# Adding a low-rank adapter to a layer's weights on VectorE instead of TensorE

## The chip, the cores and the metric

The kernel runs on the 8 cores of one Trainium2 chip. Each core works on one image of the batch of 8, with the same program and its own copy of all weights, and the cores exchange nothing. The metric is the device time of the slowest core in microseconds; lower is better. Times of one kernel are given as the median of several runs.

## What is computed

Two attention layers over an image of 32 x 32 positions and 192 channels, with 12 heads of 16 channels and relative position terms for rows and columns. Each layer takes a group norm of x, attends, projects and adds the result to x. Layer 1 has in addition a low-rank adapter of rank 4 on its q, k and v weights:

```
x = x + L0(_gn(x), ...)
x = x + L1(_gn(x), ...)

def lora(A, Bm):                      # A: 4 x 192, Bm: 192 x 4
    d = x_flat @ A.T @ Bm.T * SCALING # SCALING = 1/4
q = qkv[0] + lora(lora_q_A, lora_q_B) # k and v likewise
attn = q * SCALE @ k.T + rel_h + rel_w
out = softmax(attn) @ v
return out @ proj_w.T + proj_b
```

Since (x W) + (x A' B') / 4 = x (W + A' B' / 4), the kernel adds A' B' / 4 to the weights of layer 1 once, before they are used.

## The kernel before

A core keeps its image in `t.x` (96 partitions x 2 chunks x 1,024 positions, all in 32-bit floats). A layer has a prologue (statistics, normalisation, the q, k and v products, relative position terms, the operands of the first pairs laid out) and then the attention loop. Every engine runs its own program: `tensor_layer`, `scalar_layer`, `vector_layer`, `pool_layer` and, for the loads of SyncE's queue, `sync_layer`. They meet in semaphores only.

The attention loop goes over 6 pairs of heads (p = 0 to 5), with 8 steps each (s = 0 to 7, one block of 128 keys). A step has four score products (`score_unit`, L564), two exponentials of 128 x 1,024 on ScalarE (L725) and eight value products (`values`, L574) that gather in the accumulator `t.acc[p % 2]`. TensorE computes the scores of step n + 1 (`ahead`) before the values of step n. It issues in order.

The operands of a pair stand in `t.q[p % 2]` and `t.k[p % 2]`. For pairs 2 to 5 they come from DRAM scratch: once the values of pair p - 1 are finished, SyncE issues the loads for pair p + 1 (`place_stored`, with `place_q` L399, `place_k` L406, the columns at L423 and `place_rows` L414): 8 loads with 1,792 KB in all. The two loads of `place_rows` write 8 partitions each. Their semaphore is `S.operands[p % 2]`. TensorE waits for it before the first scores of the pair. VectorE waits for it too, and then makes three copies of q (`spread`, L837); TensorE needs the first of them at step 2 of the pair, the second at step 4, the third at step 6.

VectorE's order in the loop is written out by hand in `vector_layer`. For each p it runs: `spread(p + 1)`, `normalise(p)` (L843 to L862, after the last values of pair p; TensorE waits for it before the values of pair p + 2, since these take the same accumulator) and `check_range` (L762, L763). At p = 1 of layer 0 the hook `weights` runs ahead of `spread(2)`. It holds `second_weights`: `add_adapters`, `scale_weights`, `split_weights`, `set_tables`, all for layer 1.

GpSimd (POOL) stores the operands of the later pairs to the scratch in DRAM (`pool_layer`: scratch_h, then scratch_w, scratch_q from `t.q_both`, scratch_k, 1 MB each store), and right after these stores issues the loads of layer 1's weights (`load_weights`, L317 to L323): `w` 432 KB, `qk_bias`, `v_bias`, `lora_a` 9 KB, `lora_b` 9 KB, `table_rows` 63 KB.

The adapter: TensorE makes the products of A and B for q, k and v in three groups (`lora_products`, L336), each of two matmuls with 4 rows in use and 192 columns (the trace counts four instructions for the two). The hooks of `tensor_layer` put them before the values of the steps (1, 4), (1, 5) and (1, 6). They write to `t.acc[0]`, so a wait at (2, 0) holds the values of pair 2 until VectorE has taken them. VectorE adds each group to `t.w` with two `scalar_tensor_tensor` (L348), reading PSUM.

Of the kernel before, what the change touches and what calls it, by code (L numbers as in the profile page):

```python
# [28 lines left out]
LORA_SCALE = 1.0 / 4  # L29
# [97 lines left out]
class WeightSemaphores:  # L127


    def __init__(self, nc, tag):  # L130
# [6 lines left out]
        self.lora_done = sem("lora_done")  # L137
# [96 lines left out]
class Tiles:  # L234


    def __init__(self, nc, ctx):
# [11 lines left out]
        self.lora_a = sb("lora_a", [4, 3, C])  # L249
        self.lora_b = sb("lora_b", [4, 3, C])  # L250
# [49 lines left out]
        self.k_both = self.late[:]  # L300
        self.heads = self.late[:, 0:NC2]
# [13 lines left out]
def load_weights(eng, t, io, W):  # L315
# [10 lines left out]
def weight_loads(io):  # L326
    return 16 * (5 if "lora_a" in io else 3)


def lora_products(nc, pe, t, io, W, j):  # L330

    pe.wait_ge(W.w_loaded, weight_loads(io))
    if j:
        pe.wait_ge(W.lora_added, NC2 * j)
    for c in range(NC2):
        last = nc.tensor.matmul(t.acc[0][0:CH, C * c:C * (c + 1)], t.lora_a[:, j, CH * c:CH * (c + 1)], t.lora_b[:, j, :],  # L336
                                start=True, stop=True)
    last.then_inc(W.lora_done, 1)


def add_adapters(nc, dve, t, io, W):

    dve.wait_ge(W.w_loaded, weight_loads(io))
    for j in range(3):
        dve.wait_ge(W.lora_done, j + 1)
        for c in range(NC2):
            dst = t.w[:, c, C * j:C * (j + 1)]
            nc.vector.scalar_tensor_tensor(dst, t.acc[0][0:CH, C * c:C * (c + 1)], LORA_SCALE, dst, ALU.mult, ALU.add  # L348
                                           ).then_inc(W.lora_added, 1)
    dve.wait_ge(W.lora_added, 3 * NC2)  # L350
# [125 lines left out]
def tensor_layer(nc, pe, t, S, W, proj_w, G, exact, clock, hooks):  # L476
# [175 lines left out]
    for n in range(STEPS):  # L652
# [10 lines left out]
        if (p, s) in hooks:  # L663
            hooks[p, s]()
# [101 lines left out]
def vector_layer(nc, dve, t, S, W, proj_b, G, layer, exact, hooks, x_loaded=None, x_moved=None):  # L766
# [113 lines left out]
    for p in range(PAIRS):  # L880
# [19 lines left out]
        if p + 1 < PAIRS:  # L900
            spread(p + 1)
        normalise(p)
# [51 lines left out]
def pool_program(nc, block, t, G, S, W, io, shared, scratch, used, own):  # L954
# [4 lines left out]
    def _(pool):  # L959
# [17 lines left out]
        pool.wait_ge(S[0].spread, VARIANTS - 1)  # L977
        load_weights(pool, t, io[1], W[1])
# [15 lines left out]
def other_programs(nc, block, t, G, fast, renewed, io, shared, scratch, out):  # L994
# [29 lines left out]
    def _(pe):  # L1024
        def adapters(j):
# [166 lines left out]
```

## Time and profile before

| | us |
|---|---|
| median of 3 runs | 328.46 |
| lowest and highest | 328.14, 330.72 |
| profiled execution | 328.98 |
| its span on the slowest core | 327.2 |
| spans of the eight cores | 323.4 to 327.2 |

The span runs from the first to the last instruction of the slowest core; the device time of the same execution has 1.8 us more around it. In the profile PE is TensorE (PEld its weight loads), ACT ScalarE, DVE VectorE, POOL GpSimd, and SPq the DMA queue of SyncE. L12 is line 12 of the kernel. All times in it are in us from the start of the span, unless marked ns. Layer 0's loop runs from about 51 to 160, layer 1's from about 207 to 312.

### The profile page before, as it was taken

The numbers are of one execution on the slowest core, as the hardware profiler recorded it, in microseconds if no ns is written. First come the engines' busy times: TensorE is split into PE (matmuls) and PEld (weight loads), VectorE is DVE, ScalarE is ACT, GpSimd is POOL, SyncE is SP. The second block draws the span as 40 slices with busy tenths as digits, with TensorE's granted clock in tenths as the row PEclk, the third lists the DMA queues.
The fourth block names the chain that finished last, engine by engine and source line by source line (L and its number), as shares of the span: only waits on it lengthen the run. The fifth ranks groups of instructions, "written<-read, shape, count | busy, mean of one in ns | idle before, by whom it ended". The sixth has DMA issues, their size and how long they took to land.

```text
span 327.2 us, 4349 instructions; the slowest of 8 cores (323.4 to 327.2 us)
## 1 busy us (share of the span) xinstructions
PE 300.3 (92%) x1665; PEld 154.9 (47%) x1665; DVE 175.5 (54%) x333; ACT 235.9 (72%) x273; POOL 35.4 (11%) x45
## 2 busy tenths in 40 slices
PE   2699967999999999999999996699999999999992
PEld 1589953344433344343358996333344343334420
DVE  1799644064394909291469964433455464728070
ACT  1278524889699999999428852499999989999911
POOL 5307206200000000000000720400000000000000
PEclk9999995999999999999999999699999999999997
DMA  6409898977154553500000989792717171720003
GB/s 157 95 23 135 209 339 227 293 207 188 35 109 117 101 126 80 144 2 1 0 3 0 148 193 372 198 367 95 178 31 185 38 187 40 171 55 2 0 0 104
DMA packets 12635, 40.52 MB, mean 124 GB/s; under 512 B 2664, under 2 KB 3544, under 8 KB 11584
## 3 DMA queue, kind: packets, MB, share of 16 engines
q1 hardware_dynamic: 9216, 24.14, 34.9%
q0 software_dynamic: 3120, 15.44, 14.0%
q10 hardware_dynamic: 272, 0.60, 0.7%
q8 instruction: 14, 0.23, 0.3%
q14 instruction: 13, 0.11, 0.1%
HBM read 18.41 MB, written 15.47 MB: 104 GB/s over the span
## 4 chain that ended last, share of the span: by engine, by line
PE 84%; DMA 8%; DVE 3%; SPq 1%; ACT 1%; issue 1%
PE scores L564 34%; PE acc L574 29%; PE scores L546 7%; DMA q<-split 6%; PE scores L511 5%; DMA v_bias<-in_L_v_bias 3%; PE scores L482 2%; PE acc L546 2%; PE scores L581 2%; DVE late L862 1%; PE acc L581 1%; PE acc L336 1%; DVE recips L850 1%; PE acc L640 1%; SPq L916 1%
## 5 line engine op out<-in xcount | busy, mean ns | idle before, releaser
L725 ACT ACTIVATE probs_ring<-scores 128x1024 f32<-128x1024 f32 x192 | 185.8, 1023 | 37.9 <-PE scores L564 37.8
L564 PE MATMUL scores<-q,k 128*128 128x512 f32 x384 | 117.6, 430 | 10.7 <-DMA q<-split 10.7
L564 PEld LDWEIGHTS scores<-q,k 128*128 128x128 f32 x384 | 67.0, 194 | 98.3 <-issue 46.4
L574 PE MATMUL acc<-probs_ring,v 128*32 128x512 f32 x768 | 102.8, 609 | 0.0
L837 DVE CAST q<-q 112x2048 fp32r<-112x2048 f32 x36 | 42.0, 1222 | 77.3 <-DMA q<-scratch_h 68.2
L862 DVE TENSOR_TENSOR late<-acc,inverses 32x512 f32<-32x512 f32 (+1 forms) x48 | 33.0, 687 | 1.5
L574 PEld LDWEIGHTS acc<-probs_ring,v 128*32 128x32 f32 x768 | 15.4, 108 | 36.7 <-issue 31.9
L460 POOL CAST q<-q_both 128x512 fp32r<-128x512 f32 x12 | 12.2, 1074 | 136.2 <-DVE q_both L813 136.2
L843 DVE STREAM_TRANSPOSE turned<-acc 128x512 f32<-128x512 f32 x12 | 8.6, 716 | 29.1 <-PE acc L574 28.9
L511 PE MATMUL scores<-split 96*128 96x512 f32 x72 | 18.7, 420 | 0.0
L482 PE MATMUL scores<-averages 96*96 96x192 f32 x48 | 12.2, 412 | 4.5 <-DMA averages<-in_averages 4.5
L511 PEld LDWEIGHTS scores<-split 96*128 96x128 f32 x72 | 14.5, 204 | 3.5 <-DVE split L802 0.4
L850 DVE RECIPROCAL recips<-turned 32x16 f32<-32x16 f32 x48 | 11.8, 245 | 1.5
L482 PEld LDWEIGHTS scores<-averages 96*96 96x96 f32 x48 | 9.3, 207 | 5.7 <-DMA averages<-in_averages 4.5
L735 ACT ACTIVATE x<-acc 96x512 f32<-96x512 f32 x2 | 1.2, 592 | 14.0 <-DVE stats L1076 7.5
L546 PE MATMUL scores<-q_both,table_h 128*128 128x96 f32 x96 | 11.0, 275 | 0.0
L546 PE MATMUL scores<-q,table_w 128*128 128x96 f32 x96 | 11.0, 275 | 0.0
L546 PEld LDWEIGHTS scores<-q,table_w 128*128 128x128 f32 x96 | 10.9, 192 | 0.0
L546 PEld LDWEIGHTS scores<-q_both,table_h 128*128 128x128 f32 x96 | 10.9, 192 | 0.0
L581 PE MATMUL scores<-late,proj_w 128*96 128x512 f32 (+1 forms) x24 | 10.4, 617 | 0.0
L683 ACT ACTIVATE std<-acc,eps 96x2 f32<-96x2 f32 x2 | 0.5, 258 | 13.2 <-PE acc L495 13.2
L695 ACT ACTIVATE q_both<-scores,qk_bias 64x512 fp32r<-64x512 f32 x12 | 8.2, 683 | 2.4 <-PE scores L511 2.2
(91 smaller groups left out, 211.5 us busy)
## 6 DMA issues: line engine op xcount, KB each, us to landing
scratch_h<-probs_ring POOLq DMA_DIRECT2D x6, 1024.0 KB, 10.2
q<-scratch_h SPq DMA_DIRECT2D x20, 256.0 KB
scratch_w<-split POOLq DMA_DIRECT2D x4, 1024.0 KB, 9.8
q<-scratch_w SPq DMA_DIRECT2D x8, 512.0 KB
k<-scratch_k SPq DMA_DIRECT2D x24, 128.0 KB
scratch_q<-q_both POOLq DMA_DIRECT2D x2, 1024.0 KB, 13.8
scratch_k<-late POOLq DMA_DIRECT2D x2, 1024.0 KB, 15.0
q<-scratch_q SPq DMA_DIRECT2D x8, 256.0 KB
```

The source lines that it names most:

```text
L460: nc.gpsimd.tensor_copy(turned, lines).then_inc(S.q_turned, 1)
L482: nc.tensor.matmul(t.banks[NC2 * NHALF - 1][0:CH, 0:2 * CH], t.averages[:, 0, :], t.averages[:].rearrange("p a c -> p (a c)"), start=True, ...
L511: last = nc.tensor.matmul(t.banks[u], (t.w_hi, t.w_lo)[w_part][:, c, bass.ts(tile, 128)], (t.x_hi, t.x_lo)[x_part][:, c, half(n)], start=( ...
L546: last = nc.tensor.matmul(dst, table, window(is_w, line), start=(i == 0), stop=(i == REL_LINES - 1), skip_group_check=True)
L564: last = nc.tensor.matmul(dst[:, half(n)], t.k[p % 2][:, e, bass.ts(s, 128)], t.q[p % 2][:, e, s // COLBLOCKS, half(n)], start=True, stop= ...
L574: last = nc.tensor.matmul(t.acc[p % 2][head_block(n, e), :], t.v[:, 2 * p + e, s, :], probs[:, e, half(n)], start=(s == 0), stop=(s == KTI ...
L581: return nc.tensor.matmul(dst, proj_w[rows, c, CH * oc:CH * (oc + 1)], t.heads[rows, c, queries], start=start, stop=stop)
L725: nc.scalar.activation(t.probs[n % P_RING][:, e, :], score_buffer(t, m)[:], ACT.Exp, bias=-SHIFT).then_inc(S.exp_done, 1)
L837: nc.vector.tensor_copy(t.q[p % 2][0:MAIN, :, v, :], t.q[p % 2][0:MAIN, :, 0, :].bitcast(F32)).then_inc(S.spread, 1)
L843: nc.vector.transpose(t.turned[:], acc[:]).then_inc(S.sums_turned, 1)
L850: nc.vector.reciprocal(t.recips[block, :], sums).then_inc(S.inverted, 1)
L862: nc.vector.tensor_tensor(t.heads[first:first + rows, chunk, half(n)], acc[block, :], t.inverses[block, :], ALU.mult).then_inc(S.behind_se ...
```

## The change

TensorE makes no adapter products any more, and the hooks of `tensor_layer` and the wait at (2, 0) are gone. VectorE adds the adapter as 4 rank-one updates to each of 6 blocks of 96 x 192 weights: 24 `scalar_tensor_tensor`, each of which multiplies a row of B (the same on all partitions) by a column of A (one number for each partition) and adds it to `t.w`. Before that one small instruction multiplies A by 1/4. Between the four ranks VectorE waits for its own earlier additions.

A now lies as 96 partitions x 24 numbers. B is loaded to 96 partitions, 2,304 numbers on each, by a DMA that reads one row of DRAM for every partition. It has no space of its own and goes into the first 96 partitions of `q_both`. So POOL waits, ahead of the loads of layer 1's weights, until scratch_q is stored and the operands of pair 1 have landed.

VectorE's order changes at p = 1 and p = 2 of layer 0: `spread(2)`, then the adapters, `normalise(1)`; `spread(3)`, then scaling, splitting and tables, `normalise(2)`.

```diff
-        self.lora_a = sb("lora_a", [4, 3, C])
-        self.lora_b = sb("lora_b", [4, 3, C])
+        self.lora_a = sb("lora_a", [CH, NC2 * 3 * RANK])
+        self.lora_b = self.q_both[0:CH].bitcast(F32).rearrange("p u n -> p (u n)")[:, 0:3 * RANK * C]
...
-        eng.dma_start(t.lora_a[:], io["lora_a"].rearrange("j r n -> r j n")).then_inc(W.w_loaded, 16)
-        eng.dma_start(t.lora_b[:], io["lora_b"].rearrange("j r n -> r j n")).then_inc(W.w_loaded, 16)
+        eng.dma_start(t.lora_a[:], io["lora_a"]).then_inc(W.w_loaded, 16)
+        eng.dma_start(t.lora_b, io["lora_b"].rearrange("(o n) -> o n", o=1).broadcast_to((CH, 3 * RANK * C))).then_inc(W.w_loaded, 16)
...
-def lora_products(nc, pe, t, io, W, j):
-
-    pe.wait_ge(W.w_loaded, weight_loads(io))
-    if j:
-        pe.wait_ge(W.lora_added, NC2 * j)
-    for c in range(NC2):
-        last = nc.tensor.matmul(t.acc[0][0:CH, C * c:C * (c + 1)], t.lora_a[:, j, CH * c:CH * (c + 1)], t.lora_b[:, j, :],
-                                start=True, stop=True)
-    last.then_inc(W.lora_done, 1)
...
 def add_adapters(nc, dve, t, io, W):
 
     dve.wait_ge(W.w_loaded, weight_loads(io))
-    for j in range(3):
-        dve.wait_ge(W.lora_done, j + 1)
-        for c in range(NC2):
-            dst = t.w[:, c, C * j:C * (j + 1)]
-            nc.vector.scalar_tensor_tensor(dst, t.acc[0][0:CH, C * c:C * (c + 1)], LORA_SCALE, dst, ALU.mult, ALU.add
-                                           ).then_inc(W.lora_added, 1)
-    dve.wait_ge(W.lora_added, 3 * NC2)
+    nc.vector.tensor_scalar(t.lora_a[:], t.lora_a[:], LORA_SCALE, None, ALU.mult).then_inc(W.lora_scaled, 1)
+    dve.wait_ge(W.lora_scaled, 1)
+    for r in range(RANK):
+        if r:
+            dve.wait_ge(W.lora_added, 3 * NC2 * r)
+        for j in range(3):
+            row = t.lora_b[:, C * (RANK * j + r):C * (RANK * j + r + 1)]
+            for c in range(NC2):
+                at = (c * 3 + j) * RANK + r
+                dst = t.w[:, c, C * j:C * (j + 1)]
+                nc.vector.scalar_tensor_tensor(dst, row, t.lora_a[:, at:at + 1], dst, ALU.mult, ALU.add).then_inc(W.lora_added, 1)
+    dve.wait_ge(W.lora_added, 3 * NC2 * RANK)
...
-        if (p, s) in hooks:
-            hooks[p, s]()
         pe.wait_ge(S.exp_done, 2 * n + 2)
         values(p, s, t.probs[n % P_RING])
...
-        elif p == 1:
-            if "weights" in hooks:
-                dve.wait_ge(S.w_stored, 32)
-                hooks["weights"]()
...
         if p + 1 < PAIRS:
             spread(p + 1)
+        if p == 1 and "adapters" in hooks:
+            hooks["adapters"]()
+        if p == 2 and "weights" in hooks:
+            dve.wait_ge(S.w_stored, 32)
+            hooks["weights"]()
         normalise(p)
...
         pool.wait_ge(S[0].spread, VARIANTS - 1)
+        pool.wait_ge(S[0].q_stored, 16)
+        pool.wait_ge(S[0].operands[1], 16 * operand_loads(1))
         load_weights(pool, t, io[1], W[1])
```

## Rows read from the trace of the kernel before

**Rows 1.** The page: busy time by engine, and the chain that ended last.
```profile
PE 300.3 (92%) x1665; PEld 154.9 (47%) x1665; DVE 175.5 (54%) x333; ACT 235.9 (72%) x273; POOL 35.4 (11%) x45
...
PE scores L564 34%; PE acc L574 29%; PE scores L546 7%; DMA q<-split 6%; PE scores L511 5%; DMA v_bias<-in_L_v_bias 3%; PE scores L482 2%; PE acc L546 2%; PE scores L581 2%; DVE late L862 1%; PE acc L581 1%; PE acc L336 1%; DVE recips L850 1%; PE acc L640 1%; SPq L916 1%
```

**Rows 2.** Timeline of TensorE in pair 1 (start, us, line, what).
```profile
79.30 1.06 PE L574 MATMUL acc<-probs_ring,v 128*32 128x512 f32 x8
...
81.42 0.89 PE L336 MATMUL acc<-lora_b,lora_a 4*96 4x192 f32 x4
82.23 1.07 PE L574 MATMUL acc<-probs_ring,v 128*32 128x512 f32 x8
...
88.12 1.06 PE L574 MATMUL acc<-probs_ring,v 128*32 128x512 f32 x8
89.12 1.19 PE L564 MATMUL scores<-q,k 128*128 128x512 f32 x4
90.24 1.07 PE L574 MATMUL acc<-probs_ring,v 128*32 128x512 f32 x8
```

**Rows 3.** Timeline of ScalarE there (in brackets: idle before, and what ended it).
```profile
84.06 1.94 ACT L725 ACTIVATE probs_ring<-scores 128x1024 f32<-128x1024 f32 x2 [1.00 <-PE scores L564]
```

**Rows 4.** Timeline of the SP queue: its issues.
```profile
52.60 2.15 SPq L414 DMA_DIRECT2D q<-scratch_h  x2
71.95 1.22 SPq L399 DMA_DIRECT2D q<-scratch_q  x2
...
91.37 1.21 SPq L399 DMA_DIRECT2D q<-scratch_q  x2
```

**Rows 5.** Timeline of POOL: issues of layer 1's loads.
```profile
55.36 0.67 POOL L317 DMA_DIRECT2D w<-in_L_qkv_w  x1
...
57.72 0.60 POOL L322 DMA_DIRECT2D lora_b<-in_L_lora_b  x1
```

**Rows 6.** Timeline of VectorE, pairs 1 to 3.
```profile
66.52 3.50 DVE L837 CAST q<-q 112x2048 fp32r<-112x2048 f32 x3 [11.80 <-DMA q<-scratch_h]
...
88.23 0.62 DVE L348 SCALAR_TENSOR_TENSOR w<-acc,w 96x192 f32<-96x192 f32 x2 [2.34 <-PE acc L336]
...
91.93 3.49 DVE L837 CAST q<-q 112x2048 fp32r<-112x2048 f32 x3
95.33 0.70 DVE L843 STREAM_TRANSPOSE turned<-acc 128x512 f32<-128x512 f32 x1
...
100.88 0.16 DVE L763 TENSOR_REDUCE highs<-recips 128x1 f32<-128x16 f32 x1
105.71 3.50 DVE L837 CAST q<-q 112x2048 fp32r<-112x2048 f32 x3 [4.67 <-DMA q<-scratch_h]
```

**Rows 7.** Timeline of TensorE around the start of pair 3.
```profile
106.08 1.19 PE L564 MATMUL scores<-q,k 128*128 128x512 f32 x4
...
109.32 1.06 PE L574 MATMUL acc<-probs_ring,v 128*32 128x512 f32 x8
```

**Rows 8.** Waits of the SP queue, 35 to 130 (in total, times, longest).
```profile
SPq L418 <- DMA scratch_q<-q_both: 14.1, 1, 14.1
```

**Rows 9.** Windows: engines' busy time; the last three columns are clock, DMA share, GB/s.
```profile
53.00:57.00 4.00, 4.00 (x14) 1.36 (x14) 1.73 (x2) 3.31 (x4) 4.00 (x6) 0.50 1.01 308
62.00:64.00 2.00, 2.00 (x13) 0.74 (x12) 0.00 (x0) 1.94 (x2) 0.00 (x0) 1.00 1.03 334
72.00:74.00 2.00, 2.00 (x13) 0.71 (x13) 1.84 (x6) 1.82 (x3) 0.00 (x0) 1.00 0.29 63
74.00:78.00 4.00, 4.00 (x25) 1.60 (x24) 3.52 (x7) 3.64 (x5) 0.00 (x0) 1.00 0.82 182
82.00:84.00 2.00, 2.00 (x13) 0.83 (x12) 0.62 (x2) 1.06 (x2) 0.00 (x0) 1.00 0.51 102
```

**Rows 10.** Timeline of TensorE at the start of pair 0.
```profile
51.25 3.75 PE L564 MATMUL scores<-q,k 128*128 128x512 f32 x8 [5.39 <-DMA q<-split]
```

**Rows 11.** Groups of VectorE by line and form (count, busy, mean ns, idle before).
```profile
L348 DVE SCALAR_TENSOR_TENSOR w<-acc,w 96x192 f32<-96x192 f32 x6 | 1.9, 349 | 9.3 <-PE acc L336 9.3
```

More of the change, by code:

```diff
@@ L28 @@
 QSCALE = HD ** -0.5
-LORA_SCALE = 1.0 / 4
+RANK = 4
+LORA_SCALE = 1.0 / RANK
 GN_EPS = 1e-5
@@ L473, in pool_layer, with tensor_layer @@
     pool.dma_start(scratch["k"].rearrange("r e g u n -> (r e g) u n"), t.k_both[:, 1:QUADS]).then_inc(S.k_stored, 16)
-def tensor_layer(nc, pe, t, S, W, proj_w, G, exact, clock, hooks):
+def tensor_layer(nc, pe, t, S, W, proj_w, G, exact, clock):
     def keep_clock(products):
@@ L1024, in _ @@
     def _(pe):
-        def adapters(j):
-            pe.wait_ge(S[0].normalised, 2)
-            lora_products(nc, pe, t, io[1], W[1], j)
-        def adapters_taken():
-            pe.wait_ge(W[1].lora_added, NC2 * 3)
-        hooks = {(1, 4): lambda: adapters(0), (1, 5): lambda: adapters(1), (1, 6): lambda: adapters(2), (2, 0): adapters_taken}
-        tensor_layer(nc, pe, t, S[0], W[0], t.proj_w[0], G, False, CLOCK[0], hooks)
-        tensor_layer(nc, pe, t, S[1], W[1], t.proj_w[1], G, False, CLOCK[1], {})
+        tensor_layer(nc, pe, t, S[0], W[0], t.proj_w[0], G, False, CLOCK[0])
+        tensor_layer(nc, pe, t, S[1], W[1], t.proj_w[1], G, False, CLOCK[1])
         pe.wait_ge(G.row_checked, 1)
@@ L1040, in exact @@
             for layer in range(LAYERS):
-                if layer:
-                    for j in range(3):
-                        lora_products(nc, pe, t, io[layer], WE[layer], j)
-                tensor_layer(nc, pe, t, SE[layer], WE[layer], t.proj_w[layer], G, True, (0, 0, 0), {})
+                tensor_layer(nc, pe, t, SE[layer], WE[layer], t.proj_w[layer], G, True, (0, 0, 0))
         if_out_of_range(pe, t, G, exact)
@@ L1060, in _, with second_adapters @@
     def _(dve):
+        def second_adapters():
+            add_adapters(nc, dve, t, io[1], W[1])
         def second_weights():
-            add_adapters(nc, dve, t, io[1], W[1])
             scale_weights(nc, dve, t, io[1], W[1])
@@ L1071, in _ @@
                       "low": lambda: set_tables(nc, dve, t, W[0], G),
-                      "weights": second_weights}, x_loaded=x_loaded)
+                      "adapters": second_adapters, "weights": second_weights}, x_loaded=x_loaded)
         for m, (n, c) in enumerate(LAST_UNITS):
@@ L1171 @@
         if layer:
-            own["lora_a"] = np.stack([f[f"{p}lora_{n}_A"] for n in "qkv"])
+            rows = np.stack([f[f"{p}lora_{n}_A"] for n in "qkv"])
+            own["lora_a"] = rows.reshape(3, RANK, NC2, CH).transpose(3, 2, 0, 1).reshape(CH, -1)
             flat = np.concatenate([f[f"{p}lora_{n}_B"].T for n in "qkv"], 1)[:, order]
-            own["lora_b"] = np.stack([flat[:, C * j:C * (j + 1)] for j in range(3)])
+            own["lora_b"] = np.stack([flat[:, C * j:C * (j + 1)] for j in range(3)]).reshape(-1)
         arrays.update({f"L{layer}_{n}": a for n, a in own.items()})
```

2 lines of the change are left out of this document (1 added, 1 removed).

## The prediction, made before the changed kernel was run

> **What bounds the kernel now.** I read the page first, for the engine shares and the chain that ended last. TensorE is busy for 300.3 of 327.2 us and makes 84% of that chain, and the scores and values of the two attention loops (L564, L574) alone make 63% of it [rows 1]. So a microsecond taken out of TensorE's loop is worth a microsecond, as long as nothing else arrives just then. The timeline of TensorE over pair 1 shows both the rhythm and what breaks it. An undisturbed step takes 90.24 - 88.12 = 2.12 us from one group of values to the next. From 79.30 to 88.12 there are three steps, with an adapter group (L336) in each, and they take 8.82 us instead of 6.36 [rows 2]. The reader should see 2.46 us of pure lengthening here. ScalarE confirms it: behind an adapter group it sits idle for 1.00 us until TensorE's scores come, so TensorE sets the step and not ScalarE [rows 3]. ScalarE's two exponentials are 1.94 us of a 2.12 us step, so ScalarE does not become the bound when the adapters go.
>
> Next I asked what else must be ready when TensorE comes to pair 2 sooner, because a loop that runs faster meets its operands earlier. That is the SP queue, VectorE's copies and the DMA windows below.
>
> **What the change removes.** Twelve short products in three groups leave TensorE: -2.46 us [rows 2]. The wait at (2, 0) for the added adapters goes too. It costs nothing now: the last addition is over at 88.85 and the group at 90.24 comes on time [rows 2, 6].
>
> **When pair 2's operands land, and when they are needed.** SP issues them when the values of pair 0 are finished, at 71.95 for pair 2 and at 91.37 for pair 3 [rows 4]. The trace of before does not show pair 2's landing, because VectorE only looks at it after the adapters. Pair 3 shows it: issued from 91.37, and VectorE's first copy starts at 105.71, released by the last load, so 14.34 us [rows 4, 6]. The same 14.34 puts pair 2 at 86.29 now. TensorE wants pair 3 at 106.08, 14.71 us after the issue and only 0.37 us after the landing [rows 4, 7]. Pair 2 it wants at 89.12 now, 2.8 us after the landing; without the adapters it wants it at 89.12 - 2.46 = 86.66, again 0.37 us after the landing [rows 2]. The 2.46 us fit, with 0.37 us to spare, if the loads of pair 2 take no longer than those of pair 3.
>
> **What the change moves: the loads of layer 1's weights.** Now POOL issues them from 55.36, lora_b at 57.72, 2.36 us later [rows 5]. They queue behind the big stores and are done before pair 2's loads begin. After the change POOL first waits for operands[1] and for q_stored. The first is in by 66.52 [rows 6]; the second ends SP's wait of 14.1 us that began at 54.75, so at 68.85 [rows 4, 8]. POOL has nothing else queued behind these loads until layer 1, so the wait itself holds nobody. But the six issues now run from 68.85, and lora_b's at 68.85 + 2.36 = 71.2, beside SP's burst from 71.95.
>
> **What the change adds: bytes.** lora_b was 9 KB. Now each of 96 partitions gets 12 x 192 floats = 9,216 B, together 885 KB. With table_rows behind it (65 KB), 950 KB are on POOL's queue, against 1,835 KB that SP loads for a pair. The rest of the loads (w, v_bias, 540 KB) is issued before 71.2 and fits into 69 to 72.5, in time that the windows show full of the same bytes today. How fast 950 KB go isn't shown for this source, which is one row of 9 KB read 96 times. The nearest rows bound it. With POOL's queue full the engines moved 334 GB/s at 62 to 64, which gives 2.8 us. SP's own tail moved 102 GB/s at a share of 0.51, so 200 GB/s for all 16 engines, which gives 4.7 us [rows 9]. I take 3.3 us, nearer to the first, since these too are loads on POOL's queue. Of that, some 0.8 us can run before SP's bytes begin (the share from 72 to 74 is 0.29), and the gaps of 74 to 78 (share 0.82) are worth 0.7 us, of which I grant half [rows 9]. So pair 2 lands 3.3 - 0.8 - 0.35 = 2.1 us later, at 88.4; the bounds are 0.5 (2.8 less 0.8, 0.7 and another 0.8 if half of lora_b is done before) and 4.7 (nothing hidden).
>
> The Trainium skill (DMA: Bandwidth & Descriptors, section "Issuing engines are not separate DMA queues") says that transfers started from any engine run on the same 16 DMA engines and interleave. By that rule moving the load to POOL's queue shields SP's loads from nothing, which is what makes the late lora_b a cost at all. The same page's fit of 2.0 us plus bytes over 436 GB/s would, as an estimate, give 950 KB 2.2 us of movement, and the stall would be 0.6 us instead of 1.7.
>
> **The stall, and what is late next.** Landing at 88.4 against a need at 86.66 leaves TensorE idle for 1.7 us at the start of pair 2. It issues in order, so the values of pair 1's last step wait behind these scores, and with them pv_done, SP's loads of pair 3, and everything after: the delay is carried to the end, not made up. I don't count a fall of TensorE's clock: it stood at 0.50 from 53 to 57 after a gap of 5.39 us, three times as long as this one [rows 9, 10].
>
> **VectorE.** Six additions of 349 ns, two in 0.62 us, go [rows 6, 11]. Twenty-four of the same size come, reading lora_b from SBUF instead of PSUM. Between 0.27 us (what the second of a pair adds to the first today) and 0.35 us each they take 6.5 to 8.4 us; with four drains and one scaling I take 7.5. In the new order VectorE copies pair 2 (3.5 us) at 88.4 to 91.9, adds until 99.4, then normalises pair 1, 5.7 us as from 95.33 to 101.04 [rows 6], until 105.1. TensorE asks for that before the values of pair 2, now at 109.32 [rows 7], then about 0.8 us earlier, at 108.5. That leaves 3.4 us. Copies of pair 3 come when its loads land at 105.71 - 0.8 = 104.9, so no later than today by more than 0.2. The scaling, splitting and tables (from 88.85 to 91.93, 3.1 us) move behind those copies [rows 6]; they end near 111.7, normalising pair 2 near 117.4, and TensorE asks for it a pair of 8 x 2.12 = 17 us after 108.5. VectorE's added work costs nothing; its cover is the 3.4 us, and each microsecond beyond it would cost one.
>
> The copies of pair 2 move ahead of the adapters. Today they start at 91.93 and the first is done near 93.1, a third of the 3.5 us in; with lora_b's twenty-four additions in front of them they would have been late. Moved, they cost nothing.
>
> **The sum.** -2.46 (products) + 1.7 (stall) = -0.8 us. The profiled execution took 328.98 us (span 327.2 and 1.8 around it), so it would take 328.2. It stands 0.5 above the median of 328.46; carried over, 327.7 us.
>
> **Rivals.** First, the contention is hidden: the idle part of the DMA engines takes lora_b, and pair 2 lands within 0.37 us of today's pattern. For it: SP's loads alone move only 182 GB/s where 334 were seen, so a second queue may mostly use what the first leaves [rows 9]. Against it: the eight engines of the tail are the ones that decide, and they have no gap after 78. It gives -2.46, so 326.0 us. Chance 0.30. Second, slower: lora_b is served slowly, at 200 GB/s or less, for the source is one row read 96 times. At 4.7 us with nothing hidden, pair 2 lands at 91.0, the stall is 4.3 us, and the kernel takes 328.46 - 2.46 + 4.3 = 330.3 us. It decides from a landing delay of 0.37 + 2.46 = 2.8 us. For it: the two loads of 256 KB that SP issued from 52.60 to 54.75 under POOL's stores landed only at 66.52 [rows 4, 6]. Against it: that was behind 4 MB and not 0.95. Chance 0.22. Third, VectorE becomes the bound: from 3.4 us more than I count, that is 0.45 us for each addition. Reading SBUF instead of PSUM speaks against it. At 0.5 us each (12.5 us with the drains, against 7.5 + 3.4) it gives 1.6 us more than my sum, 329.3. Chance 0.04. Fourth, the change doesn't do what it says, because ScalarE or the ring of scores holds the three steps above 2.12 us; steps without products just before and after speak against it [rows 2, 3]. It gives 328.5 or a little more, chance 0.04. My forecast has 0.40.
>
> **The numbers.** Stalls from 0 to 4.3 us give 326.0 to 330.3; with 0.3 us for the median's own scatter the range is 325.7 to 330.0, which leaves out part of the slow rival. A measurement of this kernel can tell about 1%, 3.3 us, from no change. Faster by over 1% has no case here, since no more than 2.46 us leave: 0.04. Slower by over 1% needs a stall of 5.8 us, past the bound, where the clock could fall as well: 0.07. Within 1%: 0.89.
>
> **What would show it.** In the profile after: three steps of pair 1 at 2.12 us (products gone); lora_b issued near 71 and on the DMA engines while SP's loads run; an idle stretch of TensorE of 1 to 2 us before the first scores of pair 2, released by a DMA to q; SP's first issue to VectorE's copy for pair 2 at about 16.4 us instead of 14.3; 24 additions in 6.5 to 8.4 us after these copies; no wait of TensorE for normalised. The prediction is wrong if pair 2 starts without a gap, if the gap is over 2.5 us, or if VectorE is the releaser of a wait at pair 2 or 3.

## The result and the profile after

The changed kernel takes 335.71 us (median of 4 runs, 333.77 to 336.94) against 328.62 us for the kernel before (now 4 runs too): 1.0177 times as long, 95% interval 1.0107 to 1.0247. Here and below the ratios leave out executions over 1.5% above the fastest of their kernel and those in which half of the chip ran at a lower clock, while medians in us are over all executions. The forecast was 327.7 us with a range to 330.0, so the time is outside the range and on the other side. The profiled execution took 336.32 us; its slowest core, core 0, spans 334.4 us (the eight cores 328.9 to 334.4, before 323.4 to 327.2).

The page after: busy time, and the chain that ended last, by engine and by line.

```profile
PE 300.6 (90%) x1653; PEld 154.1 (46%) x1653; DVE 182.0 (54%) x352; ACT 236.0 (71%) x273; POOL 36.4 (11%) x45
...
PE 62%; DMA 25%; SPq 5%; DVE 3%; issue 1%; ACT 1%; POOL 0%
PE scores L559 24%; PE acc L569 21%; DMA q<-scratch_h 15%; PE scores L506 5%; DMA scratch_h<-probs_ring 5%; PE scores L541 5%; DMA q<-split 3%; DMA v_bias<-in_L_v_bias 2%; PE scores L477 2%; SPq L401 2%; PE scores L576 2%; PE acc L541 2%; DVE late L855 1%; PE acc L576 1%; SPq L394 1%
```

Against [rows 1], TensorE's work is the same, but its share of the chain fell from 84% to 62%. The loads of q from scratch_h, which were not in the chain's list, now make 15% of it. (Where a transfer ends a wait, the chain follows it back over its whole flight, so 15% of the span isn't time lost.)

TensorE's timeline on core 0, from the steps that held the adapter products to the first steps of pair 2:

```profile
78.11 1.06 PE L569 MATMUL acc<-probs_ring,v 128*32 128x512 f32 x8
...
84.47 1.06 PE L569 MATMUL acc<-probs_ring,v 128*32 128x512 f32 x8
92.44 2.07 PE L559 MATMUL scores<-q,k 128*128 128x512 f32 x4 [6.91 <-DMA q<-scratch_h]
94.44 1.94 PE L569 MATMUL acc<-probs_ring,v 128*32 128x512 f32 x8
96.30 2.08 PE L559 MATMUL scores<-q,k 128*128 128x512 f32 x4
98.31 1.20 PE L569 MATMUL acc<-probs_ring,v 128*32 128x512 f32 x8
99.43 1.20 PE L559 MATMUL scores<-q,k 128*128 128x512 f32 x4
```

Three things can be read from it. The three steps from 78.11 to 84.47 take 6.36 us where they took 8.82 [rows 2]: the 2.46 us of gain are there. Then TensorE sits idle for 6.91 us until pair 2's q has landed. And then two steps run slowly: scores take 2.07 us instead of 1.19. From 92.44 to 99.43 two steps take 6.99 us, where two undisturbed ones take 4.24, so 2.75 us more. Together -2.46 + 6.91 + 2.75 = +7.2 us, the difference between the slowest cores of the two executions (334.4 - 327.2). That agreement is partly luck: they are different cores, and the sum leaves out a wait of 0.54 us for pair 1 that this core has at 68.50 and core 4 of the kernel before has not. The experiments have to carry it. On the other cores the idle stretch is 3.58 to 9.11 us.

Windows on core 0; the last three columns are the granted clock, the DMA share and GB/s:

```profile
74.00:78.00 4.00, 4.00 (x24) 1.52 (x20) 3.46 (x7) 3.64 (x5) 0.00 (x0) 1.00 0.95 150
78.00:82.00 4.00, 4.00 (x24) 1.66 (x24) 0.00 (x0) 3.69 (x4) 0.00 (x0) 1.00 1.01 200
...
92.00:98.00 6.00, 5.57 (x16) 2.53 (x16) 5.55 (x10) 2.32 (x3) 0.00 (x0) 0.50 0.05 5
```

The slow steps are the clock: 0.50 from 92 to 98, that is 1.2 instead of 2.4 GHz, after the idle stretch. And with lora_b and pair 2's loads under way together, the DMA engines were full (0.95 and 1.01) but moved only 150 and 200 GB/s, not the 334 at 62 to 64 in the kernel before [rows 9]. That row was not one queue alone, nor mainly loads: POOL's stores to the scratch were still under way (scratch_q's landed at 68.85), and SP's queue had packets in it. The DMA view of the kernel before for 62 to 64 (core 4; packets, MB, share of the 16 engines; q0 is POOL's queue, q1 SP's), and its window from 78 to 82:

```profile
q0 software_dynamic: 75, 0.54, 83.4%
q1 hardware_dynamic: 33, 0.13, 19.7%
...
78.00:82.00 4.00, 4.00 (x24) 2.06 (x20) 0.00 (x0) 3.64 (x4) 0.00 (x0) 1.00 0.75 189
```

The nearer comparison is SP's loads without lora_b, 182 GB/s at a share of 0.82 [rows 9] and 189 at 0.75: at a full share that would be 222 and 252. So most of the distance from 334 was there before lora_b came.

SP's first issue for pair 2, from the timeline of its queue on core 0:

```profile
70.75 1.22 SPq L394 DMA_DIRECT2D q<-scratch_q  x2
```

POOL's issues on core 0, from its timeline:

```profile
69.13 0.71 POOL L318 DMA_DIRECT2D w<-in_L_qkv_w  x1 [14.37 <-DMA q<-scratch_h]
...
72.64 0.52 POOL L323 DMA_DIRECT2D q_both<-in_L_lora_b  x1
```

The DMA view of core 0 (KB each, us from issue to landing; the view counts 1,024 B to a KB, so its 864 KB are the 885 of the text):

```profile
q_both<-in_L_lora_b POOLq DMA_DIRECT2D x1, 864.0 KB, 13.3
w<-in_L_qkv_w POOLq DMA_DIRECT2D x1, 432.0 KB, 4.2
```

VectorE's timeline on core 0:

```profile
92.41 3.50 DVE L830 CAST q<-q 112x2048 fp32r<-112x2048 f32 x3 [14.80 <-DMA q<-scratch_h]
...
96.03 8.35 DVE L344 SCALAR_TENSOR_TENSOR w<-q_both,lora_a,w 96x192 f32<-96x192 f32 x24
104.42 0.72 DVE L836 STREAM_TRANSPOSE turned<-acc 128x512 f32<-128x512 f32 x1
...
110.27 3.50 DVE L830 CAST q<-q 112x2048 fp32r<-112x2048 f32 x3
```

From SP's first issue for pair 2 to VectorE's first copy it is 92.41 - 70.75 = 21.7 us, where 16.4 was forecast. I use this one number in all that follows and call it the landing time of pair 2. Over the eight cores of the changed kernel it is 18.3 to 23.9 us, 20.5 on average. The kernel before doesn't show it, as its copies wait for VectorE [rows 6]; e3 below does. The 24 additions take 8.35 us, and no wait of TensorE in the loop ends with VectorE.

One line of the profile did not fit any rival: layer 1. There is no adapter work and no moved load in it, yet pair 1's operands come later than before. VectorE's timeline, first copies for pairs 0 and 1 of layer 1, before (core 4):

```profile
207.09 3.52 DVE L837 CAST q<-q 112x2048 fp32r<-112x2048 f32 x3 [4.50 <-DMA q<-split]
...
218.01 3.50 DVE L837 CAST q<-q 112x2048 fp32r<-112x2048 f32 x3 [7.26 <-DMA q<-scratch_h]
```

The same after (core 6):

```profile
210.31 3.52 DVE L830 CAST q<-q 112x2048 fp32r<-112x2048 f32 x3 [3.79 <-DMA q<-split]
...
224.89 3.50 DVE L830 CAST q<-q 112x2048 fp32r<-112x2048 f32 x3 [10.92 <-DMA q<-scratch_h]
```

On these two cores it is 10.9 and 14.6 us from one to the other. Over all cores it is 11.2 on average before (10.7 to 11.6) and 14.0 after (10.5 to 16.4), so single cores overlap and the averages have to be compared. I noticed it only after e5, and it is the second number of the table below.

### The profile page after: what moved, and what is told of

It is laid out like the page before. It is cut to its first block, busy times and chain, and to the rows that moved or that the text cites. A ratio compares the mean times of both kernels' runs of the same rounds, so it can differ in the third digit from the quotient of the medians.

```text
span 334.4 us, 4342 instructions; the slowest of 8 cores (328.9 to 334.4 us)
## 1 busy us (share of the span) xinstructions
PE 300.6 (90%) x1653; PEld 154.1 (46%) x1653; DVE 182.0 (54%) x352; ACT 236.0 (71%) x273; POOL 36.4 (11%) x45
## 3 DMA queue, kind: packets, MB, share of 16 engines
q0 software_dynamic: 3200, 16.31, 15.1%
## 4 chain that ended last, share of the span: by engine, by line
PE 62%; DMA 25%; SPq 5%; DVE 3%; issue 1%; ACT 1%; POOL 0%
PE scores L559 24%; PE acc L569 21%; DMA q<-scratch_h 15%; PE scores L506 5%; DMA scratch_h<-probs_ring 5%; PE scores L541 5%; DMA q<-split 3%; DMA v_bias<-in_L_v_bias 2%; PE scores L477 2%; SPq L401 2%; PE scores L576 2%; PE acc L541 2%; DVE late L855 1%; PE acc L576 1%; SPq L394 1%
## 5 line engine op out<-in xcount | busy, mean ns | idle before, releaser
L559 PE MATMUL scores<-q,k 128*128 128x512 f32 x384 | 119.0, 434 | 17.9 <-DMA q<-split 10.2
L569 PEld LDWEIGHTS acc<-probs_ring,v 128*32 128x32 f32 x768 | 15.4, 109 | 37.6 <-issue 34.0
L506 PE MATMUL scores<-split 96*128 96x512 f32 x72 | 19.1, 426 | 0.0
L506 PEld LDWEIGHTS scores<-split 96*128 96x128 f32 x72 | 14.8, 207 | 3.6 <-DVE split L795 0.4
L843 DVE RECIPROCAL recips<-turned 32x16 f32<-32x16 f32 x48 | 11.7, 245 | 1.5
L541 PEld LDWEIGHTS scores<-q_both,table_h 128*128 128x128 f32 x96 | 10.9, 192 | 0.0
L541 PEld LDWEIGHTS scores<-q,table_w 128*128 128x128 f32 x96 | 10.9, 192 | 0.0
## 6 DMA issues: line engine op xcount, KB each, us to landing
scratch_h<-probs_ring POOLq DMA_DIRECT2D x6, 1024.0 KB, 10.5
```

Source lines behind the costliest of these rows:

```text
L506: last = nc.tensor.matmul(t.banks[u], (t.w_hi, t.w_lo)[w_part][:, c, bass.ts(tile, 128)], (t.x_hi, t.x_lo)[x_part][:, c, half(n)], start=( ...
L541: last = nc.tensor.matmul(dst, table, window(is_w, line), start=(i == 0), stop=(i == REL_LINES - 1), skip_group_check=True)
L559: last = nc.tensor.matmul(dst[:, half(n)], t.k[p % 2][:, e, bass.ts(s, 128)], t.q[p % 2][:, e, s // COLBLOCKS, half(n)], start=True, stop= ...
L569: last = nc.tensor.matmul(t.acc[p % 2][head_block(n, e), :], t.v[:, 2 * p + e, s, :], probs[:, e, half(n)], start=(s == 0), stop=(s == KTI ...
L843: nc.vector.reciprocal(t.recips[block, :], sums).then_inc(S.inverted, 1)
```

## The experiments

Theory **bytes**: lora_b's 885 KB share the DMA engines with pair 2's loads, and all the loss is there. Theory **one row**: it is slow because 96 partitions read one row of 9 KB. From e9 on there is a third, **addresses**.

| kernel | ratio to before (95%) | landing of pair 2, us | layer 1, pair 0 to pair 1, us |
|---|---|---|---|
| before | 1 | not seen | 11.2 |
| changed | 1.0177 (1.0107 to 1.0247) | 20.5 | 14.0 |
| e1, 96 rows in DRAM | 1.0225 (1.0147 to 1.0303) | 18.7 | 14.7 |
| e2, 74 KB of B | 1.0031 (0.9994 to 1.0067) | 16.1 | 14.4 |
| e3, before without adapter | 0.9943 (0.9898 to 0.9989) | 14.5 | 11.7 |
| e4, lora_b after pair 2 | 1.0115 (1.0058 to 1.0172) | 14.5 | 15.1 |
| e5, lora_b after pair 5 | 1.0003 (0.9956 to 1.0049) | 15.1 | 14.1 |
| e6, before and 885 KB more | 1.0120 (1.0079 to 1.0162) | after the need | 11.4 |
| e7, only lora_b waits | 1.0109 (1.0042 to 1.0176) | 19.1 | 15.5 |
| e8, lora_b behind pair 2 on SP's queue | 1.0064 (1.0030 to 1.0099) | 16.8 | 15.4 |
| e9, changed, old addresses | 1.0155 (1.0113 to 1.0197) | 18.9 | 11.3 |
| e10, e5, old addresses | 0.9942 (0.9917 to 0.9966) | 14.9 | 11.5 |
| e11, before, new addresses | 1.0071 (1.0034 to 1.0108) | not seen | 14.8 |
| e12, e2, old addresses | 0.9989 (0.9944 to 1.0034) | 14.9 | 11.7 |
| e13, e1, old addresses | 1.0142 (1.0121 to 1.0163) | 18.7 | 11.4 |
| e14, 442 KB of B, old addresses | 0.9993 (0.9958 to 1.0029) | 16.8 | 11.1 |
| e15, e8, old addresses | 1.0002 (0.9956 to 1.0047) | 17.1 (see e15) | 13.4 (see e15) |

The last two columns are means over the eight cores of one profiled execution each, and cores of one execution lie up to 5.5 us apart (17.6 to 21.5 in e9, 14.5 to 18.8 in e14, 18.3 to 23.9 in the changed kernel). Differences of a few tenths mean nothing.

**e1, the same bytes from 96 rows.** In DRAM lora_b is 96 x 2,304 numbers.

```diff
-    eng.dma_start(t.lora_b, io["lora_b"].rearrange("(o n) -> o n", o=1).broadcast_to((CH, 3 * RANK * C)))
+    eng.dma_start(t.lora_b, io["lora_b"])
```

> The changed kernel with one edit: lora_b stands in DRAM 96 times, so each partition reads its own copy; same bytes, same queue, same moment. In the changed kernel pair 2's operands took 21.7 us from SP's first issue to VectorE's copy on core 0 (18.3 to 23.9 over the cores), against 14.3 before. Theory 'bytes': what delays pair 2 is 885 KB on the same DMA engines; the time stays near 335.7 us (334 to 337) and the 18 to 24 us stay. Theory 'one row': 96 readers of one 9 KB row are served slowly; with copies pair 2 takes about 16.4 us and the kernel 327 to 329.5.

335.22 us against the changed kernel's 335.71, and ratios of 1.0225 against 1.0177: no gain in the time. Pair 2 landed at 18.7 instead of 20.5 us in the profile, so one row was not refuted cleanly. e13 repeats it.

**e2, few bytes.**

```diff
-    eng.dma_start(t.lora_b, ...broadcast_to((CH, 3 * RANK * C)))
+    eng.dma_start(t.lora_b[:, 0:C], io["lora_b"][0:C]...broadcast_to((CH, C)))
...
-            row = t.lora_b[:, C * (RANK * j + r):C * (RANK * j + r + 1)]
+            row = t.lora_b[:, 0:C]
```

> The changed kernel, with only the first row of B loaded (192 numbers for each of 96 partitions, 74 KB instead of 885 KB) and used for all of the adapter; VectorE's work stays. The output is not the reference's, for the adapter is another one. Theory 'bytes' and theory 'one row' both expect pair 2's operands at 14.3 to 15.3 us, a stall of 0 to 1 us, and 326.0 to 327.2 us. If instead the move of layer 1's other loads (0.6 MB) into this time is what costs, or VectorE's longer work, the time stays over 330.

Most of the loss goes with the bytes: from 335.71 to 330.31 us (ratio from 1.0177 to 1.0031), pair 2 from 20.5 to 16.1. But both theories had said 326.0 to 327.2, and 16.1 is not 14.5. Some 3 us were left that neither explains.

**e3, the first term alone.**

```diff
-        hooks = {(1, 4): ..., (1, 5): ..., (1, 6): ..., (2, 0): adapters_taken}
+        hooks = {}
...
-            add_adapters(nc, dve, t, io[1], W[1])
```

> The kernel before, with neither the adapter products on TensorE nor their additions on VectorE; the loads stay. The output leaves the adapter out. This prices the first term of the prediction alone: three steps of pair 1 go from 2.94 to 2.12 us, 328.6 - 2.5 = 326.1 us. If ScalarE or the score buffers hold these steps, it stays above 327.5. If the loads of pair 2 at 14.3 us do not fit a loop that is 2.5 us shorter, TensorE waits at the start of pair 2 and the gain is smaller by that wait.

327.20 us, a ratio of 0.9943, so 1.9 us less. That is a little under the 2.46, and the profile shows why: with a loop that is 2.5 us shorter, pair 2 landed at 14.5 us on average (13.9 to 15.3) and TensorE waited for a load on two cores, on one for 0.21 and 0.54 us, on the other for 0.59. The 0.37 us of slack that the prediction worked out were real, and gone on these cores.

**e4, lora_b after pair 2's operands.** POOL waits for them ahead of lora_b alone; the other loads are early; VectorE adds after `normalise(1)`.

```diff
-        load_weights(pool, t, io[1], W[1])
+        load_weights(pool, t, io[1], W[1], b_apart=True)
+        pool.wait_ge(S[0].operands[0], 16 * operand_loads(2))
+        load_b(pool, t, io[1], W[1])
```

> VectorE adds the adapter as in the changed kernel, but lora_b is loaded alone and only after pair 2's operands have landed (the other loads of layer 1 are issued as early as before the change), and VectorE adds after normalising pair 1. Both theories on the delay expect pair 2 undisturbed and about 326.1 us. It is higher if lora_b (issued near 86) is still under way when pair 3's loads begin near 89: with the rate of the changed kernel, 885 KB in some 10 us, pair 3 would come 1 to 4 us late, 327 to 330 us.

332.50 us, above the range. Pair 2 came at 14.5, but pair 3, whose loads begin while lora_b is still on its way, at 16.8 instead of 13.9 us, and TensorE waited 1.3 to 2.7 us there on every core. The delay moves with the bytes: whatever pair lora_b meets is late. On the two slowest cores of the profile TensorE had also waited 2.2 and 2.4 us for pair 1, before lora_b was issued; no theory so far had that.

**e5, lora_b in the idle time.** POOL waits for pair 5's operands instead; VectorE adds after `normalise(4)`, then scales and splits; the tables are made at pair 2.

```diff
-        pool.wait_ge(S[0].operands[0], 16 * operand_loads(2))
+        pool.wait_ge(S[0].operands[1], 16 * operand_loads(5))
```

> As e4 (lora_b alone and late, the other loads of layer 1 early), but lora_b is loaded only when pair 5's operands, the last ones of layer 0, have landed (near 136 us), where the DMA engines have nothing to do until layer 1; VectorE adds after normalising pair 4, then scales and splits, in its 11 us of idle time before the last values; the tables are made at pair 2. Theory 'bytes beside a pair's loads': every pair lands in about 14.3 us as before, no stall, and the kernel keeps the whole 2.4 us that e3 showed, 326.3 to 327.5 us. If VectorE's 24 additions or the loop's shorter time cost something by themselves, it stays near 328.6 or above, with VectorE as the releaser of a wait near 157 us.

330.41 us, a ratio of 1.0003: no pair meets lora_b, and yet nothing is gained. VectorE ends no wait in the loop. Instead pair 1 of layer 0 was late, 17.9 us behind pair 0 against 13.3 in e3, though at that time the two kernels do the same (e10 later had 14.4), and TensorE waited for it on four cores, 0.4 to 2.2 us. So something of the change that is neither bytes nor order costs as much as the products did. Layer 1's number sorted the kernels: 11.2 to 11.7 for those made from the kernel before (before, e3, e6), 14.0 to 15.5 for those made from the changed one.

**e6, the contention alone**, in the kernel before, products and all:

```diff
         load_weights(pool, t, io[1], W[1])
+        pool.wait_ge(S[0].q_stored, 16)
+        pool.wait_ge(S[0].operands[1], 16 * operand_loads(1))
+        pool.dma_start(t.q_both[0:CH]...[:, 0:12 * C], io[1]["lora_b"]...broadcast_to((CH, 12 * C)))
```

> The kernel before, adapter products on TensorE and all, with one DMA more: the 885 KB that put a row of 9 KB on 96 partitions, issued by POOL after scratch_q is stored and pair 1's operands have landed, as in the changed kernel; nothing reads them. The other loads stay early. This is the contention alone. In the kernel before, pair 2 lands 2.8 us before TensorE wants it. The gap between the changed kernel (20.5 us from issue to copy, mean of the cores) and e2 (16.1) says that the bytes cost 4.3 us, so TensorE should wait about 1.5 us at pair 2 on a middling core, 3 to 4 on the slowest: 330 to 332.5 us. If the bytes do no harm by themselves, 328.6.

333.46 us (1.0120), a little over the range. Nobody reads these bytes (ScalarE only waits at the start of layer 1 until they are in), so this is a cost of the transfer alone: 4 us, although the kernel before has 2.8 us of slack at pair 2. TensorE's timeline of core 7 shows it, the idle stretch and the step at the lower clock behind it:

```profile
87.73 1.06 PE L575 MATMUL acc<-probs_ring,v 128*32 128x512 f32 x8
91.28 2.08 PE L565 MATMUL scores<-q,k 128*128 128x512 f32 x4 [2.49 <-DMA q<-scratch_h]
93.28 1.94 PE L575 MATMUL acc<-probs_ring,v 128*32 128x512 f32 x8
```

**e7, only lora_b waits;** the other 0.6 MB are issued early.

```diff
-        pool.wait_ge(S[0].q_stored, 16)
-        pool.wait_ge(S[0].operands[1], 16 * operand_loads(1))
-        load_weights(pool, t, io[1], W[1])
+        load_weights(pool, t, io[1], W[1], b_apart=True)
+        pool.wait_ge(S[0].q_stored, 16)
+        pool.wait_ge(S[0].operands[1], 16 * operand_loads(1))
+        load_b(pool, t, io[1], W[1])
```

> The changed kernel, but w, qk_bias, v_bias, lora_a and table_rows (0.6 MB) are issued as early as before the change; only lora_b waits for scratch_q and pair 1's operands. e2, where only 74 KB of B were loaded, still had pair 2 at 16.1 us instead of 14.5 (e3), so the moved 0.6 MB should be worth some 1.6 us: pair 2 at about 18.9 us, and 333 to 334.5 us. If they are harmless, 335.7 as the changed kernel.

334.50 us, pair 2 at 19.1. The time is at the edge of what was expected, and its interval overlaps that of the changed kernel. By itself it settles nothing. e12 says more: at the old addresses, with the 0.6 MB moved and only 74 KB of B, pair 2 lands at 14.9, 0.4 us later than in e3.

**e8, order on one queue.** SP issues lora_b behind pair 2's eight loads.

```diff
             place_stored(p + 1, (p + 1) % 2)
+            if p == 1 and behind is not None:
+                sp.wait_ge(S.operands[1], 16 * operand_loads(1))
+                behind()                          # load_b
```

> As e4 (lora_b apart, additions after normalising pair 1, other loads early), but SP issues lora_b on its own queue, right behind pair 2's eight loads, so near 77 us. If a DMA engine takes what is queued in order on one queue, pair 2 is not delayed though the bytes are issued while its loads run (14.3 to 15.3 us), and lora_b uses the tail in which only half the engines are busy, done near 87 and before pair 3's loads: 326.5 to 328. If the engines share their time between lora_b and pair 2 on one queue as they do on two, it goes like e7, 332 or more.

332.00 us, between the two forecasts. Pair 2 landed at 16.8 us where e7 had 19.1, so 2.3 of the 3.0 us between e7 and e2 are gone. But two things differ from e7. The queue is another, and the issue is later: SP issued lora_b at 76.17 on core 3, 5.3 us after pair 2's first issue, while POOL in e7 issued it at 69.25, 0.5 us ahead of it. Whether the order on one queue shields pair 2 or the late start does was not separated; issuing lora_b from POOL at 76 would do it.

**e9 to e11, the addresses.** The change shrank lora_a's tile from 2,304 to 96 B a partition and took lora_b's tile (2,304 B) away. What stands behind them in SBUF moved by 4,608 - 96 = 4,512 B, which is not a multiple of 512 (4,608 is nine times 512). In the compiled program q_both began at byte 77,312 = 151 x 512 before and at 72,800 = 142 x 512 + 96 after, and q, k, v and the probabilities, all made of whole 512 B, moved likewise. e9 and e10 pad lora_a in the changed kernel and in e5; e11 adds 96 B to the kernel before.

```diff
 # e9, e10
-        self.lora_a = sb("lora_a", [CH, NC2 * 3 * RANK])
+        self.lora_a = sb("lora_a", [CH, 6 * C])[:, 0:NC2 * 3 * RANK]
 # e11
+        self.spare = sb("spare", [128, 24])
         self.averages = sb("averages", [CH, 2, CH])
```

> The changed kernel with lora_a's tile padded from 96 to 4,608 B a partition, so that every tile behind it in SBUF stands where it did before the change. Making lora_a small and taking lora_b's tile away had moved q_both, q, k, v and the probabilities from addresses that are multiples of 512 B to addresses 96 B beyond one. Seen so far: in layer 1, where no adapter work is left, pair 1's operands land 11 us after pair 0's in the kernels with the old addresses (before, e3, e6) and about 15 us in those with the new ones (changed, e1, e2, e4, e5, e8). Theory 'addresses': layer 1 goes back to 11 us, and the time falls by 2 to 4 us, to 332 to 333.5, the rest being lora_b's bytes. Theory 'bytes alone': 335.7 as before.

> e5 (lora_b loaded in the idle time after pair 5's operands) with the same padding. e5 had no late pair 2 but did not gain either (330.4 against 329.2, pair 1 of layer 0 landing 17.9 us after pair 0 on average instead of 13.3 in e3). Theory 'addresses': pair 1 lands as in e3 and the kernel keeps the gain of the removed products, 326.5 to 327.5 us. If it stays near 329 to 330, something else in the new order costs.

> The kernel before with one unused tile of 96 B a partition behind lora_b, which puts the operand tiles at exactly the offset (96 B past a multiple of 512) of the changed kernel; nothing else. Theory 'addresses': pair 1 of layer 1 lands some 15 us after pair 0 instead of 11, TensorE waits a little at some pairs, and the kernel is 1.5 to 3.5 us slower, 330.5 to 332.5 us. If addresses don't matter, 328.9.

VectorE's timeline, first copies for pairs 0 and 1 of layer 1, in e11 (core 3):

```profile
207.75 3.51 DVE L838 CAST q<-q 112x2048 fp32r<-112x2048 f32 x3 [3.43 <-DMA q<-split]
222.57 3.50 DVE L838 CAST q<-q 112x2048 fp32r<-112x2048 f32 x3 [11.16 <-DMA q<-scratch_h]
```

In e9 (core 0):

```profile
211.88 3.52 DVE L830 CAST q<-q 112x2048 fp32r<-112x2048 f32 x3 [3.60 <-DMA q<-split]
223.69 3.50 DVE L830 CAST q<-q 112x2048 fp32r<-112x2048 f32 x3 [8.15 <-DMA q<-scratch_h]
```

In e10 (core 2):

```profile
203.61 3.52 DVE L836 CAST q<-q 112x2048 fp32r<-112x2048 f32 x3 [3.90 <-DMA q<-split]
214.97 3.50 DVE L836 CAST q<-q 112x2048 fp32r<-112x2048 f32 x3 [7.69 <-DMA q<-scratch_h]
```

14.8 us with 96 unused bytes in the kernel before, 11.8 and 11.4 with the padding in the changed ones. Over the cores e11 has 13.1 to 16.0, e9 10.3 to 12.0 and e10 9.7 to 12.3: the mark follows the addresses. The time does too. e11 is slower than the kernel before by 0.71% (2.3 us) with an interval clear of 1, for 96 B that nobody touches; by the medians of all executions, 332.76 against 328.91 us, it is 1.2%. e10 is faster than it by 0.58% (326.91 us), where e5 was level. e9, at 333.29 us, is 2.4 us below the changed kernel by the medians but only 0.7 us by the ratios (1.0155 against 1.0177), whose intervals overlap, so that pair shows nothing on its own. Over the six pairs of kernels that differ in the addresses alone (before and e11, changed and e9, e1 and e13, e2 and e12, e5 and e10, e8 and e15) the ratio differs by 0.0071, 0.0022, 0.0083, 0.0042, 0.0061 and 0.0062, always in the same direction, 0.0057 or 1.9 us on average.

The effect has a place. It shows at pair 1 of both layers, whose loads run beside POOL's stores of 4 MB, and TensorE waits for pair 1 of layer 0 on two cores of e11 (0.63 and 1.49 us), on none of the kernel before, e9 and e10 (one core of e6, at the old addresses, has 2.12). Pairs 3 to 5 are loaded to the same tiles without a store beside them, and there the addresses make no difference: from issue to copy 13.9, 13.8 and 13.9 us in e11, and 13.9, 13.8 and 13.9 in the kernel before. So it may be the stores that became slower; no run separates them. At pair 2 it stays open too: the changed kernel and e9 differ by 1.6 us, e2 and e12 by 1.2, but e1 and e13 by nothing and e5 and e10 by 0.1.

The Trainium skill has a rule on this (DMA: Bandwidth & Descriptors, section "How a descriptor splits into AXI transactions"): a descriptor is split into transactions of 256 B that start at multiples of 256 B, so one that starts elsewhere needs an extra transaction and fetches bytes it doesn't use. At pair 1 the direction agrees with the runs; at pairs 3 to 5 they show nothing of it. For rows of 4,096 B that is 17 instead of 16, an estimate of some 6% by that section, while layer 1's landing grew from 11.2 to 14.8 us, by 32%. What makes it so much more there is not shown.

e10's DMA view shows lora_b without company (core 2):

```profile
q_both<-in_L_lora_b POOLq DMA_DIRECT2D x1, 864.0 KB, 6.1
```

A window of the same core while it runs:

```profile
140.00:142.00 2.00, 2.00 (x13) 0.72 (x12) 1.84 (x6) 1.94 (x2) 0.00 (x0) 1.00 0.93 243
```

And its timeline of VectorE, with the additions in their new place:

```profile
145.66 8.35 DVE L350 SCALAR_TENSOR_TENSOR w<-q_both,lora_a,w 96x192 f32<-96x192 f32 x24
...
155.08 0.95 DVE L366 TENSOR_TENSOR split<-w,split 96x768 fp32r<-96x768 f32 x1
156.79 0.72 DVE L842 STREAM_TRANSPOSE turned<-acc 128x512 f32<-128x512 f32 x1 [0.75 <-PE acc L575]
```

6.1 us from issue to landing, against 13.3 in company, and 243 GB/s at a share of 0.93. VectorE is done 0.75 us before the last values are. e10 is the version to keep: 326.91 us, faster than both, and with a ratio of 0.9942 it has all that e3 showed to be there (0.9943).

**e12 to e14, the size of the contention at the old addresses.** e12 is e2 and e13 is e1, both with the padding. e14 loads six of the twelve rows:

```diff
-            row = t.lora_b[:, C * (RANK * j + r):C * (RANK * j + r + 1)]
+            row = t.lora_b[:, C * ((RANK * j + r) % 6):C * ((RANK * j + r) % 6 + 1)]
```

> e2 (74 KB of B instead of 885) with the padding. e2 took 330.3 us with pair 2 landing at 16.1 us. If that was the price of moving the other 0.6 MB of layer 1's loads beside pair 2, it stays; if it was the addresses, pair 2 lands in 14.0 to 15.0 us and the kernel takes 327 us or a little less. The output is not the reference's (another adapter).

> e9 (the changed kernel with the old addresses) and lora_b 96 times in DRAM, as in e1. In e9 pair 2's operands took 18.9 us (mean of the cores), in e12 with 74 KB of B 14.9. Theory 'bytes': the 4.0 us are the time of 0.8 MB on shared engines, so 18.5 to 19.5 us again and 333 us, as e9. Theory 'one row': a good part of the 4.0 us comes from 96 readers of one row; pair 2 at about 17 us, and 330 to 331.5.

> e9 with six of B's twelve rows loaded (442 KB) and used twice. The output is not the reference's (another adapter). If the delay goes with the bytes, pair 2 takes half way between e12 and e9, 16.9 us, TensorE waits 1.5 to 2.5 us on a middling core without its clock falling, and the kernel takes about 330.5 us. If there is a fixed cost of any large broadcast, it is nearer to 18.9 us and 333; if the first half is hidden in the idle part of the engines, nearer to 15 and 328.

With 74, 442 and 885 KB pair 2 lands at 14.9, 16.8 and 18.9 us: close to a straight line, 4.0 us for 811 KB, which is 203 GB/s, and the first half is not hidden. (With the scatter over cores the line is no finer than about half a us.) e13, from 96 rows, has 18.7 us and a ratio of 1.0142 against e9's 18.9 and 1.0155. So the single row is not the reason. e12 missed its expected time (329.36 us, not 327), although pair 2 was as expected; where the rest is, I can't say from it: its interval is wide, 0.9944 to 1.0034, and on one core of its profile pair 2 still waited 1.75 us.

**e15, e8 with the padding.**

> e8 (lora_b on SP's queue right behind pair 2's loads) with the old addresses. e8 had pair 2 at 16.8 us and 332.0. The addresses account for 1.2 to 1.6 us at pair 2 and some 2.4 us in all (e11 against the kernel before, e9 against the changed one), so pair 2 at about 15.4 us and 329.5 us. If the queue's order shields pair 2 fully once the addresses are right, 14.5 us and 327.5 us.

A ratio of 1.0002, that is level with the kernel before and 1.5% better than e9 with the same bytes and addresses (the other loads are early here, and lora_b is issued later). The median is 331.21 us where 329.5 was expected. The profiled execution took 331.87 us and is not among those of the ratio. It has pair 2 at 17.1 us and layer 1 at 13.4, neither of which the addresses explain; it is the one profile that does not fit them, and nothing here rests on it.

## Why the prediction was wrong

**The products.** Right. The three steps are 2.12 us each, and e3 gives 1.9 us of gain in the time.

**The slack at pair 2.** Right, and the base of all that followed. e3 measured a landing after 14.5 us, and waits of a few tenths on two cores.

**"So pair 2 lands 2.1 us later."** Wrong, and this is the term that was mis-sized: the bytes cost 4.0 us at the old addresses (e12 to e9, e14 half way). I had taken 3.3 us for them, nearer to the 334 GB/s of rows 9, "since these too are loads on POOL's queue". That row was read wrongly: it shows POOL's stores, with SP's queue in a fifth of the engines' time. The row of SP's loads in the same group, 182 GB/s at a share of 0.82, was the near one. Then I deducted 0.8 us of head start and 0.35 of gaps. The runs show the rate of the other bound, 203 GB/s, and no deduction. The window after says the same: 150 to 200 GB/s with the engines full. The estimate of 2.2 us that stands beside the sum would have been further off still. The stall at pair 2, 1.7 us in the sum, came to 3.58 to 9.11 us over the cores. That the load is late because it shares the DMA engines, at which pair and with which releaser, was right. The reason why the slow rate would hold, that 96 readers share one row, was wrong (e13).

**What the change moves.** A small reading first: lora_b and table_rows were not in before pair 2's loads begin at 71.95 but, by their time from issue to landing on core 4, at 73.4 and 73.6; nothing hangs on it. The list itself was incomplete. It had the loads and VectorE's steps, but not the tiles: two small tiles made smaller shift everything behind them. That is worth 1.9 us in the kernel's time on average over six pairs; how much of it falls on pair 2 is open (0 to 1.6 us). No rival held it. The diff showed it in two lines, and I passed over them as bookkeeping.

**"I don't count a fall of TensorE's clock."** Wrong as soon as the stall was not 1.7 us. On core 0 the clock was 0.50 from 92 to 98, which cost 2.75 us beside 6.91 of idling. For short gaps the rows go both ways: e6's core 7 ran its next scores in 2.08 us after 2.49, and a core of e4 after 2.06, while a core of e1 ran them in 1.20 after 2.57. In the changed kernel the two cores that idled 3.58 and 3.59 us ran them in 1.19 and 1.51, the six that idled 4.56 to 9.11 in 2.07 or 2.08.

**The range.** Its top came from a stall of 4.3 us without a clock and without the shift. For the landing at the old addresses that bound nearly held: e9 is 4.3 us after e3, and the rival with a chance of 0.22 had 4.7 with nothing hidden at 200 GB/s. So this rival had the delay about right, though not its reason (e13), and its 330.3 us were still too few: e9 takes 333.29, and the changed kernel 335.71, for the clock and the addresses come on top. I also worked on one core; the metric takes the slowest of eight, and the idle stretch ran from 3.58 to 9.11 us over them.

**VectorE.** Right in what it costs: 8.35 us for the additions (6.5 to 8.4 forecast), and no wait of TensorE in the loop ends with it. But pair 3's copies do not start when its loads are in. On five of the eight cores, core 0 among them, they start right behind VectorE's other work, without idle time (the row at 110.27 above). That costs nothing, as TensorE never waits for them. That its cover is 3.4 us was not tried.

**The forms of the rivals.** "Hidden" fell with e14: even 442 KB are not hidden. "The change doesn't do what it says" fell with e3.

## What to carry to other kernels

A transfer that is added beside a just-in-time load costs its bytes at the rate that such loads reach together, measured here as some 200 GB/s, and not at the 334 of a row in which stores were under way. Read a rate from rows with the same kind of transfer. Put the added one where the queues are empty (e10), or at least issue it behind the load (e8), and work out when the needed load must land before choosing. When a tile is resized, look at what stands behind it in SBUF: 96 B between the tiles cost this kernel 0.7%, and padding gave it back. And if a part of the kernel that the change doesn't touch has become slower, look for what both parts share before refining the theory at hand.

## What the hardware did that I had not expected

- With tiles 96 B past a multiple of 512, pair 1 of layer 1 was in 14.8 instead of 11.2 us after pair 0 (e11), beside 4 MB of stores. Pairs 3 to 5, without stores beside them, took the same time at both sets of addresses.
- Full DMA engines moved very different rates: 334 GB/s while POOL's stores ran [rows 9], 222 to 252 worked out for SP's loads alone at a full share, 150 to 200 with lora_b beside them. A DMA of 864 KB took 6.1 us alone and 13.3 us in company.
- The same 885 KB disturbed pair 2 much less when SP issued them behind its loads (landing 16.8 us, e8) than when POOL issued them 0.5 us ahead of them (19.1, e7).
